# Cutting long VectorE instructions into four parts and reordering the setup of a hashed-attention, product-key-expert kernel

**Profiler page.** One profiled execution on the slowest core, in us unless ns is written; L12 is line 12 of the kernel. 1 busy time (PEld: TensorE's weight loads), 2 busy tenths in 40 slices (PEclk: granted clock), 3 DMA queues, 4 the chain that ended last, 5 costly groups with the idle time before them and its releaser, 6 DMA issues.

```text
span 10736.5 us, 168314 instructions
## 1 busy us (share of the span) xinstructions
PE 6647.6 (62%) x20046; PEld 3826.4 (36%) x20046; DVE 8310.4 (77%) x41127; ACT 3854.9 (36%) x10954; POOL 8029.8 (75%) x8205
## 2 busy tenths in 40 slices
PE   4666666656666666666666666666666666666663
PEld 3333333333333333333333333333333333333331
DVE  6777777777778777877887787777777877777784
ACT  1333333333333333333333333333333333333332
POOL 2777777777777777777777777777777777777777
PEclk7777777777777777777777777777777777777776
DMA  1333333333333333333333333333333333333333
GB/s 40 104 105 104 105 104 105 105 104 104 105 104 105 105 104 105 104 104 105 104 104 104 104 105 105 105 104 104 104 105 104 105 105 104 105 104 105 105 104 99
DMA packets 448034, 1103.28 MB, mean 103 GB/s; under 512 B 150127, under 2 KB 184238, under 8 KB 446958
## 3 DMA queue, kind: packets, MB, share of 16 engines
q0 software_dynamic: 393920, 1076.63, 35.2%
q1 hardware_dynamic: 53038, 17.77, 0.6%
HBM read 1085.34 MB, written 8.45 MB: 102 GB/s over the span
## 4 chain that ended last, share of the span: by engine, by line
POOL 70%; issue 23%; DVE 3%; PE 3%; POOLq 0%; DVEq 0%; DMA 0%; ACT 0%; SPq 0%; ACTq 0%; PEldq 0%
POOL ring L432 70%; PE ps_mix L643 0%; DVE half_i L1120 0%; PE ps_wide L524 0%; DVE ring L1191 0%; DVE half_s L1115 0%; PE ps_wide L491 0%; DVEq L880 0%; PE ps_pair L634 0%; DMA ring<-table,x_index 0%; PE ps_wide L498 0%; PE ps_tr L485 0%; DVE best_p L1146 0%; DVE expert L1159 0%; POOLq L429 0%
## 5 line engine op out<-in xcount | busy, mean ns | idle before, releaser
L432 POOL DMA_INDIRECT ring<-table,x_index x8192 | 8021.6, 979 | 2592.3 <-issue 2495.1
L643 PE MATMUL ps_mix<-ring,cst 128*128 128x512 f32 x4096 | 2410.9, 744 | 1277.4 <-ACT ring L798 1276.9
L798 ACT ACTIVATE ring<-ring,value 128x128 f32<-128x128 f32 x8192 | 2451.4, 388 | 893.0 <-DVE value L1198 893.0
L1191 DVE SCALAR_TENSOR_TENSOR ring<-ring,x_expert 128x128 f32<-128x128 f32 x8192 | 1833.4, 286 | 736.0 <-DMA ring<-table,x_index 731.3
L643 PEld LDWEIGHTS ps_mix<-ring,cst 128*128 128x128 f32 x4096 | 973.0, 247 | 2510.5 <-ACT ring L798 1399.8
L565 PE MATMUL ps_wide<-masked_v,weights 128*128 128x272 f32 x4096 | 1005.9, 399 | 28.6 <-DVE picked L1063 24.4
L485 PE MATMUL ps_tr<-cst,xhat 128*128 128x128 f32 x512 | 148.6, 385 | 1338.3 <-DVE xhat L953 1338.3
L565 PEld LDWEIGHTS ps_wide<-masked_v,weights 128*128 128x128 f32 x4096 | 757.2, 190 | 294.9 <-DVE picked L1063 119.0
L793 ACT ACTIVATE gelu<-dot 128x16 f32<-128x16 f32 x512 | 108.3, 212 | 1720.1 <-DVE ring L1191 1719.4
L1191 DVE DVE_READ_ACCUMULATOR ring<-ring,x_expert 128x1 f32 x8192 | 652.9, 80 | 0.0
L729 ACT ACTIVATE xT<-ps_tr,vec 128x256 f32<-128x256 f32 x192 | 108.3, 564 | 1347.5 <-PE ps_tr L485 1333.8
(11 more groups left out here) (209 smaller groups left out, 10074.0 us busy)
## 6 DMA issues: line engine op xcount, KB each, us to landing
emb_rows<-emb SPq DMA_DIRECT2D x15872, 0.5 KB
ring<-table,x_index POOLq DMA_INDIRECT x8192, 2.9
out<-out_rows SPq DMA_DIRECT2D x128, 64.0 KB, 2.1
w_sb<-w POOLq DMA_DIRECT2D x2, 512.0 KB, 6.2
b_row<-ids_safe SPq DMA_DIRECT2D x62, 1.0 KB
ring<-wq POOLq DMA_DIRECT2D x1, 512.0 KB, 8.2
ring<-keysT POOLq DMA_DIRECT2D x1, 512.0 KB, 8.9
ring<-wblk SPq DMA_DIRECT2D x1, 256.0 KB
```

Source lines behind the costliest of these rows:

```text
L432: pool.indirect_dma_start(out=ring[:, g % RING, s, :, :].rearrange("p a d -> p (a d)"), out_offset=None, in_=table, in_offset=bass.Indirec ...
L643: mm = pe.matmul(ps_mix[:, :, :], ident, ring[:, g % RING, 4 * n:4 * n + 4, 1, :], start=(first and n == 0), stop=(g % (GROUPS // TILES) = ...
L798: ins = act.activation(ring[:, g % RING, s, 1, :], ring[:, g % RING, s, 1, :], ACT.Copy, scale=value[:, g % RING, s:s + 1])
L1191: ins = dve.scalar_tensor_tensor(row, row, 1.0, x_expert[:, t, :], ALU.mult, ALU.mult, accum_out=dot[:, g % 2, s:s + 1])
```

**Timings so far.**

| | before |
|---|---|
| time, median of 3 | 10740.15 us (10732.17 to 10742.24) |
| profiled execution / its span | 10738.36 us / 10736.5 us |
| busy: GpSimd, VectorE, TensorE, ScalarE | 8029.8 (75%), 8310.4 (77%), 6647.6 (62%), 3854.9 us (36%) |
| chain that ended last, by engine | POOL 70%, issue 23%, DVE 3%, PE 3% |
| VectorE product of 128x1088 f32 (L1053), x256 | 1308 ns each |
| VectorE product of 128x272 f32 (L1063), x1024 | 432 ns each |
| VectorE sum of 128x544 f32 to 128x136 (L1067), x512 | 1071 ns each |
| GpSimd waiting for anything but itself | 95.8 us for the ids, 94.8 us for the first expert numbers, 2.4 us for ring slots |

**Reference program.**

```python
h = emb[x] + pos
x1, x2 = h, 0
for l in range(2):                                   # reversible token layer, 8 heads of 16
    y1 = x1 + lsh_attention(layer_norm(x2), Wqk[l], Wv[l], Wo[l], rots[l])   # 4 hashes, chunks of 64
    y2 = x2 + ffn(layer_norm(y1), W1[l], b1[l], W2[l], b2[l])
    x1, x2 = y1, y2
h = (x1 + x2) / 2
h = h + linear_attention(layernorm(h))               # q, k, v, p: linear, batch norm, relu
z = layernorm(h)                                     # product-key experts, 8 heads, top 8 of 128 x 128
sub_scores = einsum('nhcf,hcef->nhce', (z @ Wq.T + bq), keys)
s, idx = top_k(sub_scores, 8)
best_s, best_pos = top_k(s[0][:, None] + s[1][None, :], 8)
indices = the 64 expert numbers of each token
x = gelu(einsum('nd,nhkd->nhk', z, w_down[indices])) * softmax(best_s)
out = h + einsum('nhk,nhkd->nd', x, w_up[indices])
```

**Change tried.** Six kinds of VectorE instructions are cut into four each: the comparison and the product in `buckets` (`rot_hit`, `rot_won`), the values masked by chunk (`masked_v`), the division in `attention_mean`, and the comparison and product in `mark` (`is_choice`, `choice`). `masked_v`, `picked` and `hashed` are laid out with the value index outside the chunk index; `pick` treats both tiles in one instruction. In the setup, the ids and the constants have a semaphore of their own, the ids are clamped, turned and handed to GpSimd before anything else waits for the other loads, and the key products (TensorE), their copies (ScalarE) and the key biases (VectorE) go from ahead of the tower of batch 0 to places within it.

```diff
-        masked_v = sb("masked_v", [P, TILES, HEADS, HASHES * CHUNKS, VC])
+        masked_v = sb("masked_v", [P, TILES, HEADS, VC, HASHES * CHUNKS])
-        picked = sb("picked", [P, 2, TILES, HASHES * CHUNKS, VC])
-        hashed = sb("hashed", [P, HEADS, TILES, HASHES, VC])
+        picked = sb("picked", [P, 2, TILES, VC, HASHES * CHUNKS])
+        hashed = sb("hashed", [P, HEADS, TILES, VC, HASHES])
...
-            load(ids_rows[0:ids.shape[0], :], ids)
-            load(cst[:, :], consts)
+            sp.dma_start(ids_rows[0:ids.shape[0], :], ids).then_inc(ids_loaded, 16)
+            sp.dma_start(cst[:, :], consts).then_inc(ids_loaded, 16)
...
-            pe.wait_ge(setup_read, 9)
-            pe.wait_ge(key_bias_ready, 1)
+            pe.wait_ge(setup_read, 5)
+            pe.wait_ge(tensor_loaded, 4 * 16)
             pe.wait_ge(rots_loaded, 16 * HEADS)
             tail(-2, groups=False)
+            pe.wait_ge(abs_taken.sem, abs_taken.at(0, TILES))
+            keys()
             chunks(0)
+            pe.wait_ge(key_bias_taken, 1)
             attend(0)
             attention_out(0)
             second_ffn(0)
+            pe.wait_ge(key_bias_ready, 1)
             linear_attention(0)
...
             exponentials(0, range(EARLY_HEADS, HEADS))
+            keys()
             attention_out(0)
...
+            def quarters(n):
+                return [slice(k * n // 4, (k + 1) * n // 4) for k in range(4)]
...
-            dve.wait_ge(loaded, 16 * LOADS)
+            dve.wait_ge(ids_loaded, 16 * 2)
...
+            dve.wait_ge(setup_psum, 1)
+            dve.tensor_copy(ids_col[:, :], ps_tr[:, 0:P])
+            dve.drain()
+            dve.tensor_copy(ids_now[:, :], ids_col[:, 0:TILES]).then_inc(ids_ready.sem, 1)
+            dve.wait_ge(loaded, 16 * LOADS)
...
-                    step(dve.tensor_tensor(rot_hit[:, :, :], rot_abs[:, t, :, :],
-                                           rot_max[:, :].unsqueeze(2).to_broadcast([P, ORDERS, ROTS]), ALU.is_equal))
...
+                    for o in quarters(ORDERS):
+                        dve.tensor_tensor(rot_hit[:, o, :], rot_abs[:, t, o, :],
+                                          rot_max[:, o].unsqueeze(2).to_broadcast([P, ORDERS // 4, ROTS]), ALU.is_equal)
+                    dve.drain()
...
-                for four in range(2):
-                    n = slice(4 * four, 4 * four + 4)
+                for head in range(HEADS):
                     for t in range(TILES):
...
+                        ins = dve.tensor_tensor(masked_v[:, t, head, :, :],
+                                                v_one[:, t, head, :].unsqueeze(2).to_broadcast([P, VC, HASHES * CHUNKS]),
+                                                seen[:, t, HASHES * head:HASHES * (head + 1), :].rearrange("p r c -> p (r c)")
+                                                .unsqueeze(1).to_broadcast([P, VC, HASHES * CHUNKS]), ALU.mult)
...
+                step(dve.tensor_tensor(picked[:, head % 2, :, :, :], by_chunk,
+                                       own[:, :, HASHES * head:HASHES * (head + 1), :].rearrange("p t r c -> p t (r c)").unsqueeze(2)
+                                       .to_broadcast([P, TILES, VC, HASHES * CHUNKS]), ALU.mult).then_inc(pv_taken.sem, 1))
+                dve.tensor_reduce(hashed[:, head, :, :, :].rearrange("p t v r -> p (t v r)"),
+                                  picked[:, head % 2, :, :, :].rearrange("p t v (r c) -> p (t v r) c", r=HASHES), AX_X, ALU.add)
...
+                for c in quarters(CAND):
+                    dve.tensor_tensor(choice[:, c, :].rearrange("p c (n k) -> p c n k", k=TOPK),
+                                      is_choice[:, c, :].rearrange("p c (n k) -> p c n k", k=TOPK),
+                                      pair_i[:, n, c].rearrange("p n c -> p c n").unsqueeze(3).to_broadcast([P, CAND // 4, HEADS, TOPK]), ALU.mult)
+                dve.drain()
...
-            dve.wait_ge(setup_read, 9)
-            ids_ahead(0)
+            dve.wait_ge(setup_read, 5)
             tail(-2, groups=False, next_one=False, gathered_first=True)
...
             chunks(0)
+            key_biases()
             for n in range(HEADS):
                 pick(0, n)
...
             half_sums(0)
+            split_key_biases()
             second_ffn(0)
```

More of the change, by code:

```diff
@@ L180, in build @@
         seen = sb("seen", [P, TILES, ORDERS, CHUNKS])
-        masked_v = sb("masked_v", [P, TILES, HEADS, HASHES * CHUNKS, VC])
+        masked_v = sb("masked_v", [P, TILES, HEADS, VC, HASHES * CHUNKS])
         weights = sb("weights", [P, HEADS, TILES, SEQ])
-        picked = sb("picked", [P, 2, TILES, HASHES * CHUNKS, VC])
-        hashed = sb("hashed", [P, HEADS, TILES, HASHES, VC])
+        picked = sb("picked", [P, 2, TILES, VC, HASHES * CHUNKS])
+        hashed = sb("hashed", [P, HEADS, TILES, VC, HASHES])
         inv_sum = sb("inv_sum", [P, TILES * ORDERS])
-        hashed_n = picked[:, :, :, :, :].rearrange("p a t c v -> p (a t c v)")[:, 0:TILES * ORDERS * DH].rearrange("p (n d) -> p n d", d=DH)
+        hashed_n = (picked[:, :, :, :, :].rearrange("p a t v c -> p (a t v c)")[:, 0:TILES * ORDERS * DH]
+                    .rearrange("p (n d r) -> p n d r", d=DH, r=HASHES))
         attended = sb("attended", [P, TILES, P])
@@ L219, in build @@
         wblk_rows, wblk_scaled = (ring[:, n, 0:2, :, :].rearrange("p a b d -> p (a b) d") for n in (1, 2))
-        masked_flat = masked_v[:, :, :, :, :].rearrange("p t h c v -> p (t h c v)")
+        masked_flat = masked_v[:, :, :, :, :].rearrange("p t h v c -> p (t h v c)")
         choice = masked_flat[:, 0:ROWS * CAND].rearrange("p (c n) -> p c n", c=CAND)
@@ L241, in halves_bank @@
             return (ps_wide[0][:, 0:512], ps_wide[0][:, 512:1024], ps_pair[0], ps_pair[1])[n % 4]
+        ids_loaded = sem("ids_loaded")
         loaded = sem("loaded")
@@ L255, in build @@
         setup_keys = sem("setup_keys")
+        keys_taken = sem("keys_taken")
+        key_bias_taken = sem("key_bias_taken")
         key_bias_ready = sem("key_bias_ready")
@@ L445, in _ @@
         def _(pe):
-            pe.wait_ge(loaded, 16 * LOADS)
             pe.wait_ge(ids_wrapped, 1)
@@ L461, in _, with keys @@
             pe.matmul(ps_wide[0][:, 512:512 + P], first_value[:, :], w_o0[:, :], start=True, stop=True).then_inc(setup_psum, 1)
-            pe.wait_ge(tensor_loaded, 4 * 16)
-            for four in range(2):
-                pe.wait_ge(setup_read, 5 + 2 * four)
+            def keys():
+                for four in range(2):
+                    for half in range(2):
+                        rows = slice(64 * half, 64 * half + 64)
+                        for n in range(4):
+                            mm = pe.matmul(ps_wide[four][:, 512 * half + n * EXPERTS:512 * half + (n + 1) * EXPERTS],
+                                           wq_rows[rows, 4 * four + n, :], key_rows[rows, 4 * four + n, :], start=True, stop=True)
+                        mm.then_inc(setup_keys, 1)
                 for half in range(2):
                     rows = slice(64 * half, 64 * half + 64)
-                    for n in range(4):
-                        mm = pe.matmul(ps_pair[half][:, n * EXPERTS:(n + 1) * EXPERTS], wq_rows[rows, 4 * four + n, :],
-                                       key_rows[rows, 4 * four + n, :], start=True, stop=True)
+                    pe.wait_ge(keys_taken, 2 * half + 2)
+                    for n in range(HEADS):
+                        mm = pe.matmul(ps_wide[half][0:3, n * EXPERTS:(n + 1) * EXPERTS], bq3[rows, n, :], key_rows[rows, n, :],
+                                       start=True, stop=True)
                     mm.then_inc(setup_keys, 1)
[L474 to L479, removed]
             def turn(it, n, source):
@@ L565, in attend @@
                             mm = pe.matmul(pv_bank(head, t)[:, 0:MASKED], weights[:, head, kt, t * P:(t + 1) * P],
-                                           masked_v[:, kt, head, :, :].rearrange("p c v -> p (c v)"),
+                                           masked_v[:, kt, head, :, :].rearrange("p v c -> p (v c)"),
                                            start=(kt == 0), stop=(kt == TILES - 1))
@@ L717, in _, with keys @@
             act.activation(bias_row[:, :], ps_pair[1][0:1, 0:3 * P], ACT.Copy).then_inc(setup_read, 1)
[L718 to L722, removed]
+            def keys():
+                for four in range(2):
+                    for half in range(2):
+                        act.wait_ge(setup_keys, 2 * four + half + 1)
+                        act.activation(key_x[:, 4 * four:4 * four + 4, half, :],
+                                       ps_wide[four][:, 512 * half:512 * half + 512].rearrange("p (n e) -> p n e", e=EXPERTS),
+                                       ACT.Copy).then_inc(keys_taken, 1)
             def turned(it, n, scale=None, bias=None):
@@ L923, in _ @@
             dve.sem_inc(setup_scaled, 1)
-            dve.wait_ge(setup_psum, 1)
```

(59 more changed lines are left out.)

**After the run.** New time over old: 0.9847, so faster.

The changed kernel takes 10567.97 us (median of four, 10565.79 to 10571.42) against 10736.16 us before: a ratio of 0.9847, 95% interval 0.9836 to 0.9859, or 168 us less. The profiled spans are 10564.0 and 10736.5 us.

The account below looks back on a forecast made before the run. The prediction took GpSimd's 8192 gathers to bound the loop. Shorter holds (127 us) and the setup with shorter sums (23 us) were to save 150 us, giving 10590 us, range 10530 to 10650.

Parts of the forecast that it names:

- GpSimd's gathers bound the loop, and VectorE's own time counts for nothing there: Loop: 8192 gathers at 979 ns, some 0.30 us issue between two, fill the span but setup and end; VectorE has slack.
- A gather is held, from about 0.15 us after its start, until the running instruction ends, and is freed between two that follow each other directly: Loop's gathers: a running two-input VectorE instruction holds them; undisturbed 0.95 us, two beside long instructions 1.97 and 2.03 us.
- The cut instructions cause some 205 us: Loop: some 85% of about 240 us, the gathers' excess over 0.95 us each, comes from the instructions that are cut.
- Holds go with the square of the length, so that 0.38 of them stay: Cut instructions in the loop: four quarters leave a quarter, about 0.38 with fixed costs; saves 0.62 of 205, about 127 us.
- 432 and 1308 ns: VectorE durations for 272 and 1088 elements, named for the fixed cost of each cut part in the loop.
- by chance: Loop: gathers meet VectorE instructions by chance, a hold costs the instruction's rest, so cost goes with the square of length.
- The setup gives 23 us: 30 out, 10 back, a few from shorter sums: Setup, whole on the path: 30 us leave, about 10 return through delayed chunks, attention and second feed-forward; net 20, plus a few.
- shorter sums: First tower: shorter sums return a few us more on top of the setup's net 20 us.
- the parts' fixed cost: Cut instructions in the loop: each part's fixed cost raises the share of holds that stays from a quarter to about 0.38.
- The prediction's sum of 150 us: Whole kernel: 127 us from shorter holds in the loop plus 23 us from setup and first tower.

**Why the prediction was right, and where it was not.**

The main cause of the gain is the cutting. The loop is a row of 8192 gathers on GpSimd, and a gather that begins while a VectorE instruction with two input tensors in SBUF is running is held until that instruction ends. Before the change such holds cost 249 us, 211 of them at the six kinds that were cut; after it 108 and 75. With these six whole again and everything else of the change kept, the kernel took 10697.9 instead of 10568.0 us, and its gathers grew by 134.9 us, against the 136 us between 211 and 75.

The points of the prediction, one by one:

- *GpSimd's gathers bound the loop, and VectorE's own time counts for nothing there.* Right. In the kernel with the six whole, the new layout brought the sums of each head to 720 instead of 1071 ns, VectorE was busy 8061.7 instead of 8310.4 us, and yet the gathers took 977 ns, near the 979 of before. The other way round, cutting made VectorE's instructions longer in sum (1.74 against 1.49 us for the largest) and the loop shorter.
- *A gather is held, from about 0.15 us after its start, until the running instruction ends, and is freed between two that follow each other directly.* Right on how a hold ends, for 742 of the 743 held gathers before the change. What counts is two inputs in SBUF, not length: the sum of 2.29 us with one input held none of the 182 gathers under it, nor did the merged pick of 0.72 us after the change, which takes one input from PSUM. The short dot products, 0.29 us with both inputs in SBUF, did: 29 us in all. But which gathers are held, the prediction left out: it depends on which of the two begins first. In the trace of before, 623 gathers began 0.04 us or more after such an instruction (of more than two elements a partition) and were still under it 0.17 us in; 622 of them were held. Where the instruction began later than that, up to 0.13 us into the gather, 107 of 1664 gathers were held, by 7.7 us in all. So the product of the rotations, 0.69 us with both inputs in SBUF, cost nothing before the change: each of the 62 gathers that it met had begun before it. The Trainium skill says in "SBUF — State Buffer", section "SBUF: two separate sides", that VectorE and GpSimd share one pair of ports under an exclusive lock, that whichever starts first keeps it for the whole instruction, and that a VectorE instruction with two SBUF inputs takes it against a GpSimd operation that reads SBUF. By that rule a hold ends with the VectorE instruction and not in proportion to its traffic, and the trace agrees. By the same rule a gather that starts first would block VectorE to its end, and there the trace does not agree: the comparison of the rotations that began 0.04 us into a gather of 0.94 us took 1.23 us, as long as the one that began ahead of its gather.
- *The cut instructions cause some 205 us.* Measured 211.
- *Holds go with the square of the length, so that 0.38 of them stay.* Right in the sum (75 of 211, or 0.36), but by luck. The durations that it named, 432 and 1308 ns, give 4 x (432/1308)^2 = 0.44, or some 115 us saved of 205 instead of 127. And it was wrong kind by kind. The largest product of `mark` kept 0.14 of its holds and the comparison of the rotations 0.18; the comparison of `mark` kept 0.64; the values masked by chunk rose from 25 to 35 us. The step that failed is "by chance": gathers do not meet the instructions at random. Undisturbed they start every 1.25 us. Four whole instructions of 1.25 us each kept nearly that pace, so that the first gather was held once, by 1.08 us, and the next two ran freely. The sixteen parts, 5.72 us in all and 0.435 us each, follow at 0.352 us ((5.72 - 0.435)/15); four of them make 1.41 us, a little over 1.25, and from the second gather under them on, each was held by about 0.15 us, to the end of the fourth part on, and started 1.41 us after the one before. The kinds that kept more and those that kept less than forecast cancelled.
- *The setup gives 23 us: 30 out, 10 back, a few from shorter sums.* Measured 17.4 us to the first gather; the term was sized too large. The chain that ended last, after (start, us, what):

```profile
25.18 0.42 DVE y L990
...
76.67 4.67 PE ps_wide L472 x32
81.35 3.15 PE ps_wide L479 x32
84.50 0.58 PE ps_tr L553 x4
...
91.94 2.27 DVE ring L951 x2
94.25 16.72 PE ps_wide L567 x64
111.00 0.72 DVE picked L1088
...
116.07 0.70 PE ps_tr L575 x2
```

and before:

```profile
111.35 1.08 PE ps_tr L551 x4
...
116.21 3.62 PE ps_wide L565 x8
...
138.76 0.70 PE ps_tr L573 x2
```

The embeddings are added at 25.18 us, 31 sooner than their landing at 56.02 before. The key products (76.67 to 84.50) stand ahead of the chunks, where the lead over the kernel before is down to 26.9 us (111.35 less 84.50); the key biases and the cut masking behind them bring it to 22.0 (116.21 less 94.25). Shorter sums gave little: the attention's products (16.72 us on TensorE) now set the pace of the eight heads, and the lead is 22.7 us when they are done. The rest of the first tower loses 5.3 us more. The cutting itself took 3.3 us of the lead, by the first gather in the kernel with the six whole (179.3 us); the prediction priced the parts' fixed cost in the loop alone, where it is free, and not in the first tower, where it lies on the path.

Two things came to the gain that the prediction did not have. An undisturbed gather took 948.8 ns in the profile of before and 947.2 after, some 14 us over 8192. The kernel before with `mark` alone cut (947.5) and the changed kernel with the six kinds whole (947.0) have no edit in common and both lie at the lower value, so it hardly belongs to the change. What it comes from stays open. And where the loop lies in VectorE's instruction stream seems to count: with the old setup and all else changed, the time was 10606.2 us, with two more instructions ahead of the loop 10587.7, and the changed kernel has those two. By this one pair of runs, 18.5 us hang on a side effect of the new setup, not on its order; the holds were 130.7 us without the two instructions and 109.9 with them. The prediction's sum of 150 us stands against 172 between the two profiled spans, with its terms off both ways: the setup 6 us too large, the holds 14 too small (127 against 141, dot products and all others included), the 14 us of the undisturbed gathers not foreseen.

**What to carry to other kernels.**

Where GpSimd issues the gathers that bound a kernel, look in the timeline for gathers longer than the rest and for the VectorE instruction whose end frees them; instructions with two SBUF inputs are the ones to shorten or to give one input from PSUM, and VectorE time may be spent on it where it has slack. Look, too, which of the two begins first: before the change, a gather that began ahead of the instruction mostly ran freely. Cut lone long instructions, but look at the pace first where several follow each other: a train of instructions about as long as the gathers' own cadence costs one hold, a train of short ones can hold gather after gather. Before a gain of some 0.2% is put down to an edit, see whether the pauses of an engine's instruction stream have moved.

**What was not expected of the hardware.**

VectorE paused about 0.43 us at fixed places of its stream, with the old setup at its instructions 17, 273 and 529 of an iteration, 256 apart; two instructions more ahead of the loop moved the pauses two places forward, to 15 and 271, with another at 655, and the kernel took 18.5 us less. That these pauses are the fetching of instructions was not tried by itself. The Trainium skill, "Runtime: NRT & Kernel Launch", section "Instruction fetch mechanics", has engines refill their instructions in blocks of 256, and calls the crossing of a block mostly hidden. The traces agree only in part: the pauses lie 256 apart with the old setup, but 271 and 655 lie 384 apart, and with the six kinds whole they stood at 194, 322 and 450, 128 apart. What they are stays open.
